# Attention and FFN block on eight cores: first loads ahead of the role branch, x tiles loaded and awaited in quarters

### Which function is being tuned?

```python
# x: (4, 2048, 4096) f32; H, G, HD, REP = 32, 8, 128, 4; layernorm has eps 1e-5
def attn(x, Wq, Wkv, Wo, bo):
    q  = (x @ Wq).reshape(b, t, H, HD).transpose(0, 2, 1, 3)
    kv = (x @ Wkv).reshape(b, t, G, 2, HD).transpose(2, 3, 0, 1, 4)
    k, v = kv[:, 0], kv[:, 1]                     # each repeated for REP query heads
    scores = einsum('bhqd,bhkd->bhqk', q, k)      # causal
    ctx = einsum('bhqk,bhkd->bhqd', softmax(scores / HD ** 0.5), v)
    return ctx.transpose(0, 2, 1, 3).reshape(b, t, d) @ Wo + bo
def ffn(x, lora_A, lora_B, W, bias, lora_weights):   # 8 adapters of rank 16, scale 2
    h = einsum('bsd,nrd->nbsr', x, lora_A)
    lora_out = einsum('nbsr,nor->bso', h, lora_B * (2 * lora_weights)[:, None, None])
    return einsum('bsd,od->bso', x, W) + bias + lora_out
x = layernorm(x + attn(x, ...))
x = layernorm(x + ffn(x, ...))
```

### Which lines change?

The loads of `wkv` and of tile 0, in quarters as before, are now issued by GpSimd before it reads the core's number, and so land at the same addresses in both roles: `wkv` in one piece near the end of SBUF, tile 0 at byte 162816. The slots are moved to fit; in role 1 one slot overlaps the last two own tiles, whose loads now wait for that slot's last user. Every later tile is loaded by four DMAs of 8 chunks each, with a semaphore each, and TensorE takes it as it took tile 0: it waits for a quarter and runs that quarter's products for all accumulators before the next quarter.

```diff
+OFF_WKV = OFF_SMALL - DC * 1024
+OFF_X0 = 162816
...
+        self.own_after = []
+        for _, _, n, own in self.stream[self.n_stream:]:
+            lo, hi = self.off_xm + own * 8192, self.off_xm + (own + n) * 8192
+            used = [i for i in range(self.n_stream)
+                    if slots[i % len(slots)] < hi and slots[i % len(slots)] + 16384 > lo]
+            self.own_after.append(max(used) + 1 if used else 0)
...
-         nslot=3, nsep=5, lead=168, npe=0),
+         slots=(OFF_X0, 0, 16384), nsep=5, lead=168, npe=0),
...
-         nslot=4, nsep=1, lead=128, npe=4),
+         slots=(OFF_X0, 130048, 146432, 113664), nsep=1, lead=128, npe=4),
...
         def pool_program(g, r, m):
...
-            for c in range(4):
-                for k0, k1 in m.wkv_runs(c):
-                    g.dma_start(out=m.wkv_run(k0, k1), in_=d_wkv[:, k0:k1, :]).then_inc(S["wkv%d" % c], 16)
-                g.dma_start(out=m.x(0)[:, :, 8 * c:8 * c + 8, :],
-                            in_=x_in(0)[:, :, 8 * c:8 * c + 8, :]).then_inc(S["x0p%d" % c], 16)
-            for i in range(1, r.n_stream):
-                if i >= r.nslot:
+            for i in range(1, len(r.stream)):
+                own = i - r.n_stream
+                if own < 0 and i >= r.nslot:
                     g.wait_ge(S["t_kv"], r.kv_done[i - r.nslot + 1])
-                g.dma_start(out=m.x(i)[:, 0:r.stream[i][2]], in_=x_in(i)).then_inc(S["xt%d" % (i % r.nslot)], 16)
-            for i in range(r.n_stream, len(r.stream)):
-                g.dma_start(out=m.x(i), in_=x_in(i)).then_inc(S["xm%d" % (i - r.n_stream)], 16)
+                if own >= 0 and r.own_after[own]:
+                    g.wait_ge(S["t_kv"], r.kv_done[r.own_after[own]])
+                name = "xt%d" % (i % r.nslot) if own < 0 else "xm%d" % own
+                for c in range(4):
+                    g.dma_start(out=m.x(i)[:, 0:r.stream[i][2], 8 * c:8 * c + 8, :],
+                                in_=x_in(i)[:, :, 8 * c:8 * c + 8, :]).then_inc(S[name + "%d" % c], 16)
...
         def pe_program(t, r, m):
...
+                for c in range(4):
+                    if i == 0:
+                        t.wait_ge(S["wkv%d" % c], 16)
+                    if own is None:
+                        t.wait_ge(S["xt%d%d" % (i % r.nslot, c)], 16 * (i // r.nslot + 1))
+                    else:
+                        t.wait_ge(S["xm%d%d" % (i - r.n_stream, c)], 16)
+                    for a in range(2 + nb):
+                        if i >= 2 and c == 0 and a < 2:
+                            t.wait_ge(S["a_kv"], 2 * (i - 2) + a + 1)
+                        if i >= 2 and c == 0 and a >= 2:
+                            t.wait_ge(S["v_kv"], min(r.kv_v[i - 2] + a - 1, r.kv_v[i - 1]))
+                        for kc in range(8 * c, 8 * c + 8):
+                            mm = kv_product(a, kc)
+                        if c == 3:
+                            mm.then_inc(S["t_kv"], 1)
...
             @block.gpsimd
             def _(g):
+                for c in range(4):
+                    g.dma_start(out=wkv[:, 8 * c:8 * c + 8, :],
+                                in_=d_wkv[:, 8 * c:8 * c + 8, :]).then_inc(S["wkv%d" % c], 16)
+                    g.dma_start(out=x_first[:, :, 8 * c:8 * c + 8, :],
+                                in_=d_xs[0:2].rearrange("b p k c -> p b k c")[:, :, 8 * c:8 * c + 8, :]
+                                ).then_inc(S["xt0%d" % c], 16)
                 late = g.partition_id() % 2
                 with g.If(late == 0):
                     pool_program(g, ROLES[0], mems[0])
```

More of the change, by code:

```diff
@@ L47, with __init__ @@
 class Role:
-    def __init__(self, nt, p0, order, chunks, passes, nslot, nsep, lead, npe):
+    def __init__(self, nt, p0, order, chunks, passes, slots, nsep, lead, npe):
         self.nt, self.p0, self.order, self.chunks, self.passes = nt, p0, order, chunks, passes
-        self.nslot, self.lead, self.npe = nslot, lead, npe
+        self.slots, self.nslot, self.lead, self.npe = slots, len(slots), lead, npe
         self.nkb = p0 + nt
@@ L69, in __init__ @@
         assert self.off_top <= OFF_SMALL
[L70 to L73, removed]
+        assert slots[0] == OFF_X0 and OFF_X0 + 16384 <= OFF_WKV and self.off_mask + 512 <= OFF_WKV
+        for z, off in enumerate(slots):
+            inside = off + 16384 <= self.off_kv or off >= self.off_kv + 8 * self.kvg
+            assert inside and off + 16384 <= OFF_WKV and all(abs(off - o) >= 16384 for o in slots[:z])
         self.off_ring = self.off_xm
@@ L272, in build_nc @@
         names = (
-            [f"xt{i}" for i in range(4)] + [f"xm{i}" for i in range(5)] + [f"x0p{i}" for i in range(4)]
+            [f"xt{i}{c}" for i in range(4) for c in range(4)] + [f"xm{i}{c}" for i in range(5) for c in range(4)]
             + [f"wkv{i}" for i in range(4)] + [f"wq{i}" for i in range(NWQ)] + ["mask", "ini"]
@@ L301, in acc_ps @@
             return bank(r.bank_of["main", n])[:, 0:FW]
+        wkv = vbf(OFF_WKV, DC * 512).rearrange("p (k w) -> p k w", k=DC)
+        x_first = vbf(OFF_X0, 2 * DC * 128).rearrange("p (b k c) -> p b k c", b=2, k=DC)
         class Mem:
@@ L308, in __init__ @@
                 self.x_own = vbf(r.off_xm, r.nt * DC * 128).rearrange("p (b k c) -> p b k c", b=r.nt, k=DC)
-                self.x_slot = [vbf(r.off_xt + 16384 * s, 2 * DC * 128).rearrange("p (b k c) -> p b k c", b=2, k=DC)
-                               for s in range(r.nslot)]
+                self.x_slot = [vbf(off, 2 * DC * 128).rearrange("p (b k c) -> p b k c", b=2, k=DC) for off in r.slots]
                 self.wq = [vbf(r.off_wq + 8192 * s, DC * 128) for s in range(NWQ)]
@@ L325, in __init__ @@
                 self.bias = [vf32(o, 512) for o in r.off_bias]
[L327 to L339, removed]
             def x(self, i):
@@ L423, in kv_product @@
                         return t.matmul(kv_acc(i, a)[:, 0:nb * 128].rearrange("p (u c) -> p u c", u=nb),
-                                        m.wkv(kc)[:, a * 128:a * 128 + 128], x[:, 0:nb, kc, :],
+                                        wkv[:, kc, a * 128:a * 128 + 128], x[:, 0:nb, kc, :],
                                         start=(kc == 0), stop=(kc == DC - 1))
-                    return t.matmul(kv_acc(i, a)[:, 0:256], x[:, a - 2, kc, :], m.wkv(kc)[:, 256:512],
+                    return t.matmul(kv_acc(i, a)[:, 0:256], x[:, a - 2, kc, :], wkv[:, kc, 256:512],
```

### What did one profiled run look like?

How to read it: one execution, slowest core, us unless ns; L and a number is a source line. 1 busy time by engine, 2 the same in 40 slices (tenths; PEclk the granted TensorE clock), 3 DMA queues, 4 the chain that set the end, 5 groups by cost and what they waited for, 6 DMA issues and landing times.

```text
span 2201.0 us, 43494 instructions; the slowest of 8 cores (2172.7 to 2201.0 us)
## 1 busy us (share of the span) xinstructions
PE 2022.9 (92%) x16705; PEld 1614.2 (73%) x16768; DVE 802.7 (36%) x2050; ACT 422.5 (19%) x921; POOL 241.1 (11%) x450
## 2 busy tenths in 40 slices
PE   3999998999989898998699998999999799989996
PEld 2888974556556555555588886888888688878885
DVE  0000004545545454555332335334333332433333
ACT  0000013444544444444200002100001000020001
POOL 1000101000000000000011111011111111101110
PEclk8999999999999999999799999999999999999998
DMA  9999939888886877885898776477779999859996
GB/s 155 149 153 163 164 50 106 111 106 119 115 106 102 109 111 104 115 112 88 184 202 168 160 140 117 85 120 126 135 124 246 258 198 196 155 96 153 161 161 195
DMA packets 279795, 309.23 MB, mean 140 GB/s; under 512 B 203040, under 2 KB 207264, under 8 KB 274720
## 3 DMA queue, kind: packets, MB, share of 16 engines
q0 software_dynamic: 67040, 212.99, 60.3%
q1 hardware_dynamic: 212544, 93.37, 20.5%
HBM read 453.18 MB, written 18.87 MB: 214 GB/s over the span
## 4 chain that ended last, share of the span: by engine, by line
PE 75%; DMA 16%; DVE 3%; issue 3%; SPq 1%; ACT 1%; POOL 0%; DVEq 0%; POOLq 0%; ACTq 0%
PE P L558 41%; PE P L464 14%; DMA arena<-arena 10%; PE P L423 6%; PE P L426 5%; PE P L518 3%; PE P L489 3%; DMA arena<-xs 2%; DMA out<-arena 2%; PE P L596 1%; SPq L851 1%; DMA arena<-wo 1%; DVE arena L816 1%; DMA arena<-xo 1%; PE P L573 1%
## 5 line engine op out<-in xcount | busy, mean ns | idle before, releaser
L558 PE MATMUL P<-arena 128*128 128x256 bf16 x9216 | 1037.1, 274 | 22.4 <-DVE arena L796 11.2
L558 PEld LDWEIGHTS P<-arena 128*128 128x128 bf16 x9216 | 906.0, 98 | 135.4 <-issue 25.3
L464 PE MATMUL P<-arena 128*128 128x384 bf16 x3072 | 553.8, 328 | 1.0 <-DVE arena L724 0.8
L464 PEld LDWEIGHTS P<-arena 128*128 128x128 bf16 x3072 | 289.7, 99 | 183.4 <-issue 8.0
L796 DVE TENSOR_TENSOR arena<-P,arena 128x256 f32<-128x256 f32 x288 | 122.1, 424 | 583.5 <-PE P L573 295.9
L662 ACT ACTIVATE arena<-arena 128x128 bf16<-128x128 f32 (+8 forms) x288 | 238.6, 828 | 361.8 <-DVE arena L737 180.8
L737 DVE TENSOR_SCALAR_CACHE_REDUCE arena<-P 128x128 f32<-128x128 f32 (+7 forms) x256 | 194.0, 758 | 293.0 <-PE P L492 250.4
L518 PE MATMUL P<-arena 128*128 128x256 bf16 x720 | 106.1, 280 | 76.6 <-DMA arena<-arena 76.2
L423 PE MATMUL P<-arena 128*128 128x256 bf16 (+1 forms) x1280 | 138.4, 271 | 34.7 <-DMA arena<-xs 34.7
L423 PEld LDWEIGHTS P<-arena 128*128 128x128 bf16 x1280 | 118.5, 101 | 51.4 <-issue 35.7
L709 ACT ACTIVATE arena<-arena 128x1 f32<-128x1 f32 x18 | 5.3, 295 | 762.1 <-DVE arena L803 762.1
(11 more groups left out here) (45 smaller groups left out, 747.8 us busy)
## 6 DMA issues: line engine op xcount, KB each, us to landing
arena<-wo POOLq DMA_DIRECT2D x128, 512.0 KB, 10.5
arena<-wt POOLq DMA_DIRECT2D x128, 512.0 KB, 9.5
arena<-wq POOLq DMA_DIRECT2D x128, 256.0 KB, 5.3
arena<-xs POOLq DMA_DIRECT2D x15, 2048.0 KB, 24.6
arena<-xo SPq DMA_DIRECT2D x72, 256.0 KB, 7.8
out<-arena SPq DMA_DIRECT2D x18, 768.0 KB, 10.2
arena<-arena SPq DMA_TRANSPOSE x288, 4.5
out<-arena SPq DMA_DIRECT2D x9, 512.0 KB, 8.6
```

The source lines that it names most:

```text
L464: mm = t.matmul(out, m.wq[h % NWQ][:, kc * 128:(kc + 1) * 128], m.x_own[:, r.run(c), kc, :], start=(kc == 0), stop=(kc == DC - 1))
L558: mm = t.matmul(out, m.ctx[:, kc, i * 128:(i + 1) * 128], m.ring[k % 2][:, kc * FW:(kc + 1) * FW], start=(kc == 0), stop=(kc == DC - 1 and ...
```

### What were the times without the change?

| what | value |
|---|---|
| time, median of 3 runs | 2194.05 us (2185.16 to 2197.09) |
| the profiled execution's own time | 2202.68 us |
| span of its slowest core, core 2 | 2201.0 us |
| spans of the even cores 0, 2, 4, 6 | 2180.2, 2201.0, 2191.0, 2193.4 us |
| spans of the odd cores 1, 3, 5, 7 | 2173.9, 2175.7, 2172.7, 2177.8 us |
| TensorE busy on core 2 | 2022.9 us, 92% of the span |
| mean granted clock, even and odd cores | 0.971 to 0.973, 0.977 to 0.979 |

### Faster or slower?

New time over old: 0.9963, so close to no change.

The changed kernel takes 2186.57 us (median) against 2194.11 us for the kernel before. The ratio is 0.9963, with a 95% interval of 0.9949 to 0.9978. The gain is some 7 to 11 us. In some executions of either kernel (3 of 17 of the changed one) the cores of one die, sometimes of both, were granted a lower clock and took some per cent longer; ratios, intervals and mean spans leave these executions out. The profiled execution took 2183.87 us; core 4, an even one, was its slowest.

What follows compares the result with a forecast made beforehand. The even cores set the end, their K/V stage start bound by DMA; -6.8 idle time, -2 earlier issue and +1.5 contention sum to about -7.5 us, carried to the end: 2186.5 us, range 2176 to 2197.

Steps and rivals of the forecast that it cites:

- The idle time after tile 0 goes: Even cores' K/V stage: TensorE's idle wait from about 48.87 us until tile 1 lands whole at 55.64 us disappears, -6.8 us.
- The low clock behind the gap would be paid all the same: Even cores, after the idle time: 64 products still take 9.76 us instead of 6.99, only a little earlier.
- Earlier issue brings -2 us: Start of the even cores: issuing ahead of the branch moves GpSimd's first load, before at 3.22 us, about 2 us earlier.
- contention costs +1.5: Even cores' loads, 12 to 16 us: odd cores loading from the start cut 215 GB/s towards 165, about 0.3 MB less.
- The gain is carried to the end: After the K/V stage: about -7.5 us reaches the kernel's end, since later stages are private to the core.
- the odd cores are off the path: Odd cores gain over 10 us, which does not count because the even cores set the end.
- All eight cores in step contend more: Later stages, strongest way to the other side: whole gain lost with some more, 2206 us; slower given 0.08.

### Why the predicted time was right, and several of its steps were not

The forecast was 2186.5 us, from 7.5 us gained in the even cores' K/V stage and carried to the end. Measured were 2186.57 us, with the Q products of the even cores starting 7.2 us earlier (296.3 to 289.1 us). The main cause is that TensorE no longer waits for the whole of a tile behind tile 0: with quarters for every tile and the first loads left behind the branch, the even cores' Q products started 9.2 and 9.9 us earlier, and with the early issue alone 2.6 us later. At the end of the kernel neither part is enough by itself: the even cores ended 2.4 and 2.5 us earlier with the quarters alone, 0.3 us with the early issue alone, and 6.8 and 8.8 us with both. Side by side on one chip, both parts ended 6.3 ± 1.4 us ahead of the quarters alone. The early issue also takes the odd cores out of their K/V stage 9 us sooner than the quarters alone do, and where the odd cores are matters: with them held back by 34 us the even cores, with nearly the same early start, ended 11.5 ± 1.5 us later than in the changed kernel and 2.7 us later than before. That this is all that the early issue brings is not shown: a hold of 14 us, which puts the odd cores again 210 us behind the even ones, took 2.6 ± 1.7 us of the 6.3.

- **The idle time after tile 0 goes (-6.8 us): right.** TensorE idled for 6.07 to 7.01 us on the even cores between tile 0 and tile 1, and not at all in the changed kernel. With tile 1 alone in quarters the gap came back at tile 2, 4.6 to 7.3 us long: a quarter of one tile hides nothing for good where the loads are not yet ahead. A pair tile takes TensorE 14.0 us and the loads about 12.5, so it takes several tiles to build the lead, and quarters bridge them.
- **The low clock behind the gap would be paid all the same: wrong, by 2 us in favour.** Before, TensorE started tile 1 after 6.77 us of idling (core 2) with a granted clock of 0.50 in the stretch from 56 to 60 us, its lower level, and 64 products took 8.6 to 9.8 us on the even cores instead of 7.0. The slow start in the last quarter of tile 0 exists in both kernels; the second one existed only because of the gap and went with it. That activity releases the throttle and idling brings it back is also what the Trainium skill states (TensorE: Matmul & The Clock Gate, Part 1); the traces agree, 0.50 after the idle time and 0.96 to 1.00 where TensorE ran on.
- **Earlier issue brings -2 us and contention costs +1.5: the second was mis-sized.** The first load of the even cores went out 1.65 us earlier, but the last quarter of tile 0 began on average at 45.2 us instead of 43.2, 2 us later (44.6 and 44.1 in two more profiles of the changed kernel). So `wkv` and tile 0, six megabytes, took 3.6 us longer, and the part cost 2 us where it was to give 0.5. The even cores received 193 and 221 GB/s from 8 to 12 and from 12 to 16 us before, 104 and 168 in the changed kernel. That is 0.57 MB less, an estimated 3.4 us at 165 GB/s, nearly all of the delay. The forecast looked at the second of these stretches alone; from 215 to 165 GB/s it is 0.2 MB or 1.2 us there, where it wrote 0.3 MB and 1.5 us. It is the early issue that does it: issued early without quarters the loads got 103 GB/s from 8 to 12 us, with quarters alone 191. Part of the loss is sharing: with the odd cores silent an even core received 195 to 231 GB/s, with both loading about 165. Why even and odd cores alike got only some 105 GB/s from 8 to 12 us is open. The Trainium skill says that the two cores of a domain share its HBM bandwidth, about 425 GB/s for one alone and about 358 for each of two (HBM Reference, Specifications). The loads read f32 and deliver bf16, so an estimate doubles the rates: some 390 to 460 GB/s read alone, 330 with both. The traces agree in size; which cores share with which they do not show, as all four odd cores were silent together.
- **The gain is carried to the end, since the later stages are private to the core, and the odd cores are off the path: wrong.** With all tiles in quarters the even cores' way from the Q products to the end was 7 us longer than before, and of 9 to 10 us only 2.5 were left. The odd cores end 6 to 23 us before the even ones on average (before and in the changed kernel), so their own time does not matter, but what they do does. They are in the K/V stage until about 503 us (485 in the changed kernel), while the even cores are in attention since about 335 us. With the odd cores 196 us behind, the even cores' way from the Q products to the end was within 1 us of that before (the changed kernel) or 3 us shorter (early issue alone); with all tiles in quarters it was 7 us longer at 208 us behind, 4 us longer at 210 (the changed kernel with the odd cores held) and 10 us longer at 229. The early issue, which costs the even cores 2 us at the start, gives back 3 us in this way with whole tiles and 6 to 8 us with quarters. One execution speaks against a simple rule: with the odd cores 238 us behind, held before their first load, the even cores ended 13.9 us ahead from a start 16.3 us earlier, so their way was only 2.4 us longer.
- **"All eight cores in step contend more" as the way to lose it: the direction was wrong.** Among the kernels with all tiles in quarters, the changed one, with the odd cores closest behind the even ones (196 us), has the shortest way to the end, and holding the odd cores back after their first loads lengthened it.

At the Q products the terms as measured, -6.5 for the idle time, -2.1 for the clock and +2.0 for the later landing, make -6.6 of the -7.2 us. That the sum was right is luck: at the Q products the clock and the landing, both missed, cancelled, and beyond them the gain arrived whole although the stages behind are not private.

What stays open is the mechanism behind the Q products. One question is why quarters alone lengthen the even cores' later stages by 7 us when the odd cores stand at the same distance as before, 207 us. The odd cores' x stream in quarters, which runs beside the even cores' attention, is a suspect that was not tried by itself: odd cores with whole tiles beside even cores with quarters would tell. The new places of the tiles are another difference: the last loads of x of the odd cores, which now wait until a place is free, are issued from 427 to 429 us on in the changed kernel (cores 1 and 5) and from 436 to 440 with the quarters alone, against 406 to 407 before. But with the early issue alone they are issued at 439 to 440 us, and there the way is 3 us shorter, so their lateness alone is not the reason. The waits for transposes from 330 to 480 us, 17 us before, 11 to 12.5 in the changed kernel and 17 with the odd cores held by 34 us, do not explain that last kernel: by the end of attention its even cores had taken the same 770.7 us from the first Q product as those of the changed kernel beside it.

### What carries over to other kernels?

Where a stage starts behind its loads, wait in pieces for every tile until the loads are ahead, not only for the first; the gain is the idle time and the slow clock behind it. On a chip full of cores, a core that ends early can still move the end of the slow ones (here by 11.5 us, when its work ran 34 us later): measure a change of phase as a change of its own. When an issue is moved ahead on all cores, look at the rate from that moment on, not at one stretch of it. And judge an early gain at the end of the kernel too: here 9 us at 287 us were 2.5 us at the end in one kernel, and 7 to 8 us were 7 to 9 in another.

### What did the runs show of the hardware?

- Even and odd cores share a limit: an even core received 195 to 231 GB/s (of bf16, read as f32) with the odd ones silent, about 165 GB/s with both loading. From 8 to 12 us, just after all eight cores had issued their first eight loads, each received only some 105 GB/s.
- GpSimd's first DMA behind the branch on the core's number went out at 3.2 us in the branch's first arm (even cores) and at 8.9 to 11.9 us in its second (odd cores); ahead of the branch it went out at 1.57 us on both. With eight loads issued ahead of the branch, the first load behind it came only at 11.7 to 14.8 us (even cores) and 18.6 to 22.6 us (odd cores), in three profiles.
- Quarter loads of x, 512 KB each, ran no slower than whole tiles of 2048 KB: from 60 to 250 us core 2 received 163 GB/s with them and 157 without.
- A GpSimd fill of 128 x 8192 f32 took 7.0 us.
